# Splitting every group of four states into two pairs, with B and C shared out between TensorE, GpSimd and VectorE

### What does this kernel compute?

```python
xn = layernorm(x)                                   # 8 x 2048 x 1024
def mamba(x):                                       # once forward, once on the flipped sequence
    u, z = split(x @ win.T)                         # 2048 channels each
    u = silu(conv4(u) + bconv)
    dt, B, C = split(u @ wx.T)                      # 64, 16, 16 columns
    delta = softplus(dt @ wdt.T + bdt)
    # per channel and each of 16 states, over 2048 positions:
    h[t] = exp(delta[t] * A) * h[t-1] + delta[t] * u[t] * B[t]
    y[t] = sum over states of h[t] * C[t]
    return ((y + u * Dp) * silu(z)) @ wout.T
s = concat(mamba_f(xn), flip(mamba_b(flip(xn)))) @ wproj.T + bproj
g = silu(relu(xn @ sign(W1).T + b1) @ sign(W2).T + b2)   # ternary weights
out = x + s * g
```

### Which lines change?

Every group is now treated alike. Its first pair of states gets B from TensorE (into PSUM banks 0 and 1) and its decay from ScalarE in `hb`; C is multiplied in by GpSimd. Its second pair gets B from GpSimd in `hb`, its decay in PSUM banks 2 and 3, and C from VectorE. `duT` is doubled. All carries are kept by ScalarE. The diagonals of B are no longer made by ScalarE: each chunk's 512 values per state are stored from `dbc` into the diagonal positions of a zeroed DRAM scratch and loaded back as tiles. The waits of GpSimd on `c_done` and `capped` are dropped, and the background units stand in other places of the programs.

```diff
 def times_b(G):                        # TensorE, was b_of_group0(s, p_)
+    if G >= 1:
+        pe.wait_ge(scanned, 2 * G - 1)
     for k in range(4):
         for n in range(2):
-            i = 8 * p_ + 2 * k + n
-            pe.matmul(out=ps[:, o + n*TC + k*P : ...], lhsT=duT[:, k*P:(k+1)*P],
-                      rhs=diagB_sl(j)[:, i*P:(i+1)*P], ...)
+            i = 2 * k + n
+            pe.matmul(out=ps[:, n*TC + k*P : ...], lhsT=ring(duT, s, 2)[:, k*P:(k+1)*P],
+                      rhs=diagB_sl(j, g)[:, i*P:(i+1)*P], ...)
...
 def decay(G, p_):                      # ScalarE
+    if p_ == 0 and G >= 4:
+        act.wait_ge(y_summed, G - 3)
+    if p_ == 1 and G >= 1:
+        act.wait_ge(scanned, 2 * G)
+    for n in (2 * p_, 2 * p_ + 1):
+        act.activation(out=bank(n) if p_ else ring(hb_sl(G), n, GN), ..., func=AF.Exp)
...
 def times_c(G):                        # VectorE
     dve.wait_ge(scanned, 2 * G + 2)
-    dve.tensor_mul(out=hb_sl(G), in0=hb_sl(G), in1=ring5(Csl, q))
+    dve.tensor_mul(out=hb_half(G, 1), in0=hb_half(G, 1), in1=ring5(Csl, q)[:, 1024:2048])
...
+def times_c(G):                        # GpSimd, was times_c0(s, h_)
+    if carry_out(s):
+        pool.wait_ge(carry_a, keep_no(G))
+    pool.wait_ge(scanned, 2 * G + 1)
+    pool.tensor_mul(out=hb_half(G, 0), in0=hb_half(G, 0), in1=ring5(Csl, q)[:, 0:1024])
...
 # one step of VectorE
     scan(G0, 0)
-    keep_carry(G0 - 1)
     times_c(G0 - 1)
     delta_u(s + 1)
     scan(G0, 1)
     gate(s - 1)
     scan(G0 + 1, 0)
+    times_c(G0)
     scan(G0 + 1, 1)
     scan(G0 + 2, 0)
     times_c(G0 + 1)
     cap(s + 2)
     scan(G0 + 2, 1)
     scan(G0 + 3, 0)
     times_c(G0 + 2)
     scan(G0 + 3, 1)
...
 # one step of GpSimd
-    far(s + 1); carry_in(s + 1)
-    times_b(G0 + 2, 1); add_carry(s, 2, 0, 1)
-    times_c0(s, 0); times_c0(s, 1)
-    times_b(G0 + 3, 0); add_carry(s, 3, 0)
-    pool.wait_ge(c_done, c_no(G0 + 1))
-    pool.wait_ge(capped, s + 1)
-    times_b(G0 + 3, 1); add_carry(s, 3, 1)
-    times_b(G0 + 5, 0)
-    pool.wait_ge(c_done, c_no(G0 + 2))
-    times_b(G0 + 5, 1); add_carry(s + 1, 1, 0, 1)
-    times_b(G0 + 6, 0)
+    times_c(G0 - 1); times_b(G0 + 2)
+    far(s + 1); carry_in(s + 1)
+    times_c(G0);     times_b(G0 + 3)
+    times_c(G0 + 1); times_b(G0 + 4)
+    times_c(G0 + 2); times_b(G0 + 5)
...
 # SyncE
+def store_dg(j, g, n):
+    sp.dma_start(out=dg_diag(g, n), in_=dbc[n0:n0 + 1, o:o + TC], ...)
+def load_d(j, g):
+    sp.dma_start(out=diagB_sl(j, g), in_=dg_tile(g))
```

More of the change, by code:

```diff
@@ L570, in ring5, with diagB_sl, bcast_sl, dg_tile @@
             return t[:, (q % 5) * 2048:(q % 5 + 1) * 2048]
-        def diagB_sl(j):
-            return ring5(Bsl, j * NG)
+        def diagB_sl(j, g):
+            return ring5(Bsl, j * NG + g)[:, 0:1024]
+        def bcast_sl(j, g):
+            return ring5(Bsl, j * NG + g)[:, 1024:2048]
+        def dg_tile(g):
+            return dg_scr[g, 0:P * 1024].rearrange("(p c) -> p c", p=P)
+        def dg_diag(g, n):
+            return dg_scr[g].rearrange("(t c) -> t c", c=1025)[:, 0:1024] \
+                .rearrange("t (k m c) -> m k t c", k=4, m=2)[n, :, :, 0]
         def acx_sl(s):
@@ L631, in taken_out, with d_turn, carry_no, keep_no @@
             e.wait_ge(free[bk], k)
-        def b_no(G, h_):
+        def d_turn(j, g):
+            return 16 * (2 * (j - 1) + g // 2 + 1)
+        def carry_no(G):
             s, g = divmod(G, NG)
-            return 2 * (3 * s + g - 1) + h_ + 1
-        def c_no(G):
+            return NG * fix_no(s) + g + 1
+        def keep_no(G):
             s, g = divmod(G, NG)
[L640 to L646, removed]
+            return NG * out_no(s) + g + 1
         def x_turn(k):
@@ L757, in b_of_group0 @@
                     for n in range(2):
-                        t0 = o + n * TC + first(s)
+                        t0 = n * TC + first(s)
+                        a0 = GN * g + n
                         mm = pe.matmul(out=ps[:, t0:t0 + 1], lhsT=ident[:],
-                                       rhs=acar_sl(s)[:, 2 * p_ + n:2 * p_ + n + 1],
-                                       start=False, stop=True)
+                                       rhs=acar_sl(s)[:, a0:a0 + 1], start=False, stop=True)
                 mm.then_inc(b_product, 1)
@@ L786, in sum_states @@
                               rhs=ring(uring, s, UR), start=True, stop=False).then_inc(dskipped, 1)
-                    pe.wait_ge(c0_done, 2 * s + 2)
-                else:
-                    pe.wait_ge(c_done, c_no(G))
+                pe.wait_ge(pc_done, G + 1)
+                pe.wait_ge(c_done, G + 1)
                 for n in range(GN):
@@ L905, in tensor_program @@
                         turn_x(i, MB)
+                times_b(G0 + 1)
                 if s >= 1:
                     sum_states(G0 - 1)
-                if more:
-                    turn_du(s + 1, coming(s, 14))
                 units(s, 0)
@@ L912, in tensor_program @@
                     delta_in(s + 2)
+                if more:
+                    turn_du(s + 1, None)
+                times_b(G0 + 2)
+                sum_states(G0)
+                total(s, "1")
+                units(s, 1)
                 for a, bk in zip(us, (MU, MB)):
@@ L929, in tensor_program @@
                 total(s, "3")
-                if more:
-                    b_of_group0(s + 1, 0)
+                times_b(G0 + 4)
                 sum_states(G0 + 2)
@@ L1015, in put_dbc @@
                     act.wait_ge(st_bc[j % 2], 32 * (j // 2))
+                if j >= 3:
+                    for g in range(NG):
+                        act.wait_ge(st_dg[g], 32 * (j - 2))
                 act.activation(out=ring(dbc, j, 2)[0:96, :], in_=bank(bk)[0:96, :],
@@ L1020, in put_du @@
                 complete(act, "duT", s)
-                if s >= 1:
-                    act.wait_ge(b_product, 2 * s)
+                if s >= 2:
+                    act.wait_ge(b_product, NG * (s - 1))
                 pb = bank(MU).bitcast(BF16)
                 if j is not None:
-                    act.activation(out=bT[:].rearrange("p (k n) -> p k n", k=4),
+                    act.activation(out=bT.rearrange("p (k n) -> p k n", k=4),
                                    in_=pb[:, TC:TC + 4 * 96].rearrange("p (k n) -> p k n", k=4)
                                    [:, :, RK:RK + NS], func=AF.Copy).then_inc(bT_done, 1)
[L1028 to L1042, removed]
+                act.activation(out=ring(duT, s, 2), in_=pb[:, 0:TC], func=AF.Copy).then_inc(free[MU], 1)
             def delta_exp(s):
@@ L1086, in carry_factor, with decay @@
                                func=AF.Exp, scale=dt0[:, s % 3:s % 3 + 1]).then_inc(acx_done, 1)
-            def decay(G, *ns):
+            def decay(G, p_):
                 s, g = divmod(G, NG)
+                if s >= NSTEP:
+                    return
                 j, et, fwd, c, half = info(s)
-                if g == 0 and ns[0] == 0:
+                if g == 0 and p_ == 0:
                     act.wait_ge(delta_done, s + 1)
                     act.wait_ge(far_set, s + 1)
[L1094 to L1097, removed]
-                    col = half * 256 + et * NS + g * GN + n
[L1099 to L1106, removed]
+                if p_ == 0 and G >= 4:
+                    act.wait_ge(y_summed, G - 3)
+                if p_ == 1 and G >= 1:
+                    act.wait_ge(scanned, 2 * G)
+                elif p_ == 1:
+                    act.wait_ge(free[2], uses[2])
+                    act.wait_ge(free[3], uses[3])
+                for n in (2 * p_, 2 * p_ + 1):
+                    col = half * 256 + et * NS + g * GN + n
+                    act.activation(out=bank(n) if p_ else ring(hb_sl(G), n, GN),
+                                   in_=ring(delta, s, 3), func=AF.Exp,
+                                   scale=A_sb[:, col:col + 1]) \
+                        .then_inc(exp_ps if p_ else exp_hb, 1)
             def keep_carry(G):
-                if carry_out(G // NG):
+                if G >= 0 and carry_out(G // NG):
                     act.wait_ge(scanned, 2 * G + 2)
@@ L1216, in scalar_program @@
                         put_x(i)
-                decay(G0 + 1, 0, 1)
+                decay(G0 + 2, 0)
+                keep_carry(G0)
+                decay(G0 + 1, 1)
+                if s + 2 < NSTEP:
+                    delta_exp(s + 2)
                 if more:
-                    put_du(s + 1, newb)
-                keep_carry(G0)
-                decay(G0 + 1, 2, 3)
+                    put_du(s + 1, None)
                 evac(s, "1")
                 sweep(s, "1")
-                decay(G0 + 2, 0, 1)
-                if s + 2 < NSTEP:
-                    delta_exp(s + 2)
+                decay(G0 + 3, 0)
+                keep_carry(G0 + 1)
+                decay(G0 + 2, 1)
                 evac(s, "1b")
@@ L1242, in scalar_program @@
                         carry_factor(s + 2)
+                sweep(s, "2")
```

(167 more changed lines are left out.)

191 lines of the change are left out of this document (83 added, 108 removed).

### What did one profiled run look like?

How to read it: one execution, slowest core, us unless ns; L and a number is a source line. 1 busy time by engine, 2 the same in 40 slices (tenths; PEclk the granted TensorE clock), 3 DMA queues, 4 the chain that set the end, 5 groups by cost and what they waited for, 6 DMA issues and landing times.

```text
span 3186.7 us, 48595 instructions; the slowest of 8 cores (3161.1 to 3186.7 us)
## 1 busy us (share of the span) xinstructions
PE 2384.1 (75%) x12100; PEld 1081.7 (34%) x12100; DVE 3010.0 (94%) x2003; ACT 2565.4 (81%) x4366; POOL 2383.9 (75%) x1745
## 2 busy tenths in 40 slices
PE   5566777777776677777878878787878878687786
PEld 2222332333332233233333333333333333333332
DVE  4699998999999999999999999999999999999997
ACT  3578998889998999978888888878897777766672
POOL 1478876777777888788887777787788887777773
PEclk9778998899987888789999999999999989898997
DMA  9568776655774545522242222322232243644434
GB/s 192 169 149 193 167 162 163 146 141 156 188 192 118 152 117 146 169 83 89 80 128 85 94 83 84 123 86 88 81 115 87 85 139 102 198 123 159 133 115 129
DMA packets 324302, 415.05 MB, mean 130 GB/s; under 512 B 75456, under 2 KB 249920, under 8 KB 312512
## 3 DMA queue, kind: packets, MB, share of 16 engines
q1 hardware_dynamic: 300288, 376.65, 39.5%
q0 software_dynamic: 22736, 34.90, 7.6%
q10 hardware_dynamic: 1008, 0.40, 0.1%
HBM read 378.35 MB, written 76.81 MB: 143 GB/s over the span
## 4 chain that ended last, share of the span: by engine, by line
DVE 32%; issue 24%; PE 21%; ACT 16%; DMA 4%; DVEq 1%; POOL 1%; SPq 1%; ACTq 0%; POOLq 0%
DVE hb L1318 21%; ACT ps L1105 6%; DVE hb L1337 6%; PE ps L791 4%; PE ps L817 4%; PE ps L669 4%; ACT hb L1105 2%; PE ps L843 2%; DMA wp_scr<-ev 2%; DVE yb L1344 1%; PE ps L752 1%; PE ps L806 1%; PE ps L952 1%; DMA win<-win_sl_f 1%; ACT arena L1152 1%
## 5 line engine op out<-in xcount | busy, mean ns | idle before, releaser
L1529 POOL TENSOR_TENSOR hb<-du,Bsl 128x1024 bf16<-128x1024 bf16 x768 | 1631.4, 2127 | 321.5 <-DVE hb L1337 231.0
L1318 DVE TENSOR_TENSOR_SCAN hb<-ps,hb 128x1024 bf16<-128x1024 f32 x768 | 1716.4, 2272 | 21.7 <-ACT ps L1105 20.9
L1105 ACT ACTIVATE ps<-delta,A_sb 128x512 f32<-128x512 bf16 x1536 | 990.2, 683 | 155.5 <-DVE hb L1318 151.9
L791 PE MATMUL ps<-hb,ident 128*128 128x512 bf16 x2048 | 584.6, 419 | 509.5 <-DVE hb L1337 474.6
L1318 DVE TENSOR_TENSOR_SCAN hb<-hb,ps 128x1024 bf16<-128x1024 bf16 x256 | 580.7, 2268 | 9.9 <-PE ps L752 6.8
L1543 POOL TENSOR_TENSOR hb<-hb,Csl 128x1024 bf16<-128x1024 bf16 x256 | 537.8, 2121 | 36.3 <-ACT hcar L1111 35.6
L1337 DVE TENSOR_TENSOR hb<-hb,Csl 128x2048 bf16<-128x2048 bf16 x384 | 515.0, 1341 | 51.4 <-ACT hcar L1111 33.2
L669 PE MATMUL ps<-xn,win 128*128 128x512 bf16 x1920 | 503.7, 410 | 20.9 <-ACT duT L1028 16.6
L791 PEld LDWEIGHTS ps<-hb,ident 128*128 128x128 bf16 x2048 | 186.9, 102 | 759.8 <-issue 616.8
L1105 ACT ACTIVATE hb<-delta,A_sb 128x512 bf16<-128x512 bf16 x512 | 331.1, 709 | 0.0
L817 PE MATMUL ps<-xn,slab 128*128 128x512 bf16 x1024 | 270.2, 411 | 33.9 <-ACT big L1125 33.9
(11 more groups left out here) (108 smaller groups left out, 2612.6 us busy)
## 6 DMA issues: line engine op xcount, KB each, us to landing
win<-winq SPq DMA_DIRECT2D x208, 256.0 KB, 2.8
arena<-w1t_sl SPq DMA_DIRECT2D x64, 512.0 KB, 6.6
slab<-w1q SPq DMA_DIRECT2D x32, 1024.0 KB, 4.9
arena<-w2t_sl SPq DMA_DIRECT2D x64, 512.0 KB, 5.8
slab<-w2q SPq DMA_DIRECT2D x32, 1024.0 KB, 5.2
slab<-wp_scr SPq DMA_DIRECT2D x24, 1024.0 KB, 5.1
Csl<-bc_scr SPq DMA_DIRECT2D x32, 512.0 KB, 9.1
y_scr<-yb SPq DMA_DIRECT2D x128, 128.0 KB, 2.9
```

Source lines behind the costliest of these rows:

```text
L791: mm = pe.matmul(out=bank(YB), lhsT=ident[:], rhs=ring(hb_sl(G), n, GN), start=False, stop=(g == NG - 1 and n == GN - 1))
L1105: act.activation(out=dst, in_=ring(delta, s, 3), func=AF.Exp, scale=A_sb[:, col:col + 1]).then_inc(exp_done, 1)
L1318: dve.tensor_tensor_scan(out=h, data0=d0, data1=d1, initial=0.0, op0=ALU.mult, op1=ALU.add).then_inc(scanned, 1)
L1529: pool.tensor_mul(out=hb_half(G, h_).rearrange("p (n t) -> p n t", n=2), in0=ring(du, s, 2).unsqueeze(1).broadcast_to([P, 2, TC]), in1=rin ...
```

### How long did it take before?

| | |
|---|---|
| measured time, median of 3 | 3181.79 us (3180.6 to 3188.59) |
| profiled execution, its own time | 3188.27 us |
| profiled execution, span of its slowest core | 3186.7 us |
| VectorE busy | 3010.0 us, 94% |
| ScalarE busy | 2565.4 us, 81% |
| TensorE busy | 2384.1 us, 75% |
| GpSimd busy | 2383.9 us, 75% |
| share of the chain that ended last | VectorE 32%, issue 24%, TensorE 21%, ScalarE 16% |
| one step in the middle (same product at 1507.08 and 1529.51 us) | 22.4 us |

### What happened to the run time?

Run time went up by 15.5%.

The changed kernel takes 3706.72 us (median of 4 runs, 3666.96 to 3742.09) against 3184.02 us (median of 4, 3180.6 to 3188.59); the ratio of undisturbed runs is 1.155, with a 95% interval of [1.147, 1.164]. The profiled execution had a span of 3669.8 us, 483 us more than before.

A forecast was written before the change was run, and what follows sets the result against it. VectorE, busy 94% of the span, was taken to bound the kernel. Saving 1.6 us per step against 2.1 lost gave 0.5 us over 128 steps, some 60 us more: 3240 us, 8 in 10 between 3070 and 3390.

The forecast's parts named there:

- That VectorE sets the pace and loses to GpSimd: VectorE, busy 94% of the span, bounds the kernel; its products and GpSimd's exclude each other, so it waits for GpSimd's.
- The saving of 1.6 us per step, 200 us in all, before any price: On VectorE: C products fall from 4.0 to 2.7 us per step, and a 0.33 us carry cast goes to ScalarE.
- The price of the meetings, 2.1 us per step: VectorE's C waits 0.3 to 0.4 us four times a step; longer in the first group; du and cap can meet GpSimd.
- That the dropped waits opened the way: GpSimd had waited for VectorE's products and the cap, 321 us idle before its products; the change drops those waits.

### Why was the prediction wrong in size, and right in its direction?

The change made the kernel 15.5% slower in undisturbed runs (by the medians of all runs, 3184.0 to 3706.7 us), because GpSimd's C product waits for the group's second scan and the copy of its carry. GpSimd's C and B products, 4.2 us back to back, then lie across VectorE's short products, and the two engines don't run these at the same time: VectorE's C product took a mean of 1.64 us, and 0.66 with nothing in its way. With the first pair's carry copied by GpSimd itself, so that it waits for the first scan alone, the kernel took 3180 us in undisturbed runs; with nothing but the wait for the second scan put back into that kernel, its ratio to the kernel before was 1.130, about 3600 us.

- **That VectorE sets the pace and loses to GpSimd: right.** VectorE was busy 96% of the span after the change. Its C product took 1.64 us instead of 0.66, du (`delta*u`) 1.63 instead of 0.41, the cap 1.66 instead of 0.28. With GpSimd's products cut to a sixteenth and all else kept, the C product took 0.68 us and the kernel 3042.5 us.
- **The saving of 1.6 us per step, 200 us in all, before any price: right.** It took the C products before at their mean of 1.34 us, 4.0 us per step, and the new ones at 0.67. The C products had cost 515 us and would now cost 338 with nothing in their way; with 32 us of casts that is 209 us. Of these, 54 us are old waiting and not work: without a GpSimd product in the way a C product took 1.20 us before. In the two chunks that hand on no carry the kernel is indeed faster, 22.0 us per step against 22.5, and 23.1 against 23.9.
- **The price of the meetings, 2.1 us per step: the step that failed.** It measured 5.7 us (735 us over 128 steps: 502 for C, 156 for du, 77 for the cap). The prediction placed GpSimd's C product from 0.45 to 2.6 us after the second scan and VectorE's wish for its own at 2.2, and charged the 0.3 to 0.4 us between, four times a step, with some more for the first group, du and the cap. That picture held in two of a step's four groups, in 150 of 192 products where a carry is handed on. In the first group it left out VectorE's gating product of 0.66 us, which stands ahead of the scan: VectorE wants its C at 2.7 us, when GpSimd's B has just begun behind its C, and waits 1.9 us for all of it (89 of 96). In the third group ScalarE's copy is late, so GpSimd's C begins a mean of 2.3 us after the scan and not 0.45, and VectorE meets nearly all of it (70 of 96); the prediction had looked for this lateness in the first. In all 196 of 512 C products waited over 1.2 us, and so did 81 of 128 du and 40 of 56 caps. So the prediction priced one overlap of 0.4 us for every group, and a wish 0.4 us later already meets the start of GpSimd's next product.
- **That the dropped waits opened the way: only a part.** The prediction named the waits of GpSimd on VectorE's products and on the cap, which the change drops. Without them the kernel before lost 3.7% (3305.4 us by the median). Waits of this kind, on VectorE's C, du and cap, put into the changed kernel in front of GpSimd's C, took nearly all of the excess away (C at 0.72 us) and yet left it at 3513.2 us, because GpSimd's C came later still: TensorE waited 666 us for it before its sums, VectorE's gate 244 us for those sums. Such waits remove the clash and make GpSimd later still; starting GpSimd one scan earlier took the excess from 735 to 139 us, and TensorE waited 76 us for GpSimd's C.
- **Where the rest of the gain is.** With GpSimd on time, 3180 us is no better than before. Some 139 us of meetings are left, and GpSimd is busy 80% of the span. The first chunk still takes 29.3 us per step, against 25.1 before: VectorE waited 45 us there (157 to 640 us) for TensorE's products by B, and GpSimd stood for 79 us in front of its own weight loads, which wait for TensorE's projections. What that costs was not tried. The 3042.5 us with short GpSimd products are at most what the split could give without meetings, for they lack GpSimd's work as well; no run here reached it with the full work.

The measured meetings follow a rule of the Trainium skill, in "SBUF — State Buffer", section "SBUF: two separate sides": a VectorE operation with two inputs in SBUF shares a port pair with a GpSimd operation that reads SBUF, and one in a mode that takes two ports shares it with any; whichever starts first holds the pair for its whole instruction, and the other is blocked. The trace agrees: VectorE's C product, both inputs in SBUF, took 0.66, 1.07 or 2.54 us by how much of a GpSimd product was left, and a GpSimd B product that was issued while VectorE's C product had its turn took 2.57 us, not 2.12. The scans and the gating product, with one input in PSUM, kept a mean of 2.26 to 2.28 and of 0.66 to 0.69 us in the profile of every run.

### What carries over to other kernels?

Where GpSimd and VectorE share tensor products, look for the stretch of VectorE's program that GpSimd's products don't lengthen (here two scans, 4.4 us) and check that GpSimd's work between two of VectorE's products fits it and starts with it. Over C, du and the cap, 4.2 us of GpSimd work started with the stretch cost a mean of 0.2 us for each VectorE operation, started one scan later 0.8 us, and behind the copy as well 1.1 us. Then look at each place in the program by itself: one more operation of VectorE (here of 0.66 us) can push its product from the end of one GpSimd product to the beginning of the next. A semaphore that is waited for "just for the carry" sets that phase. When an operation gets slower while its shape shrinks and its engine shows no idle time, read how its durations are spread before its waits: here the loss was within the instruction.

### What did the runs show of the hardware that was not expected?

A VectorE product can lose more than one turn. In chunk 0 of the changed kernel, from 345 us (timeline of both engines):

```profile
344.32 2.13 POOL L1531 TENSOR_TENSOR hb<-du,Bsl 128x1024 bf16<-128x1024 bf16 x1
...
345.54 6.23 DVE L1341 TENSOR_TENSOR hb<-hb,Csl 128x1024 bf16<-128x1024 bf16 x1
346.39 0.59 POOL L1503 DMA_DIRECT2D big<-wproj_sl  x1
347.01 2.14 POOL L1555 TENSOR_TENSOR hb<-hb,Csl 128x1024 bf16<-128x1024 bf16 x1
349.09 2.12 POOL L1531 TENSOR_TENSOR hb<-du,Bsl 128x1024 bf16<-128x1024 bf16 x1
351.15 0.59 POOL L1495 DMA_DIRECT2D win<-win_sl_f  x1
```

Its 6.23 us cover the rest of one GpSimd product, a DMA issue of GpSimd and two whole products. The longest C product took 7.7 us. Elsewhere a waiting VectorE product got its turn between two GpSimd products, and it was GpSimd's next that was stretched: 232 B products took 2.3 to 2.6 us. The DMA issue is not needed for a lost turn. Of the 17 waits above 3 us, all in chunks 0 to 2, six had none in their way, as this one:

```profile
507.61 2.12 POOL L1531 TENSOR_TENSOR hb<-du,Bsl 128x1024 bf16<-128x1024 bf16 x1
...
508.44 5.99 DVE L1341 TENSOR_TENSOR hb<-hb,Csl 128x1024 bf16<-128x1024 bf16 x1
509.69 2.12 POOL L1555 TENSOR_TENSOR hb<-hb,Csl 128x1024 bf16<-128x1024 bf16 x1
511.76 2.11 POOL L1531 TENSOR_TENSOR hb<-du,Bsl 128x1024 bf16<-128x1024 bf16 x1
```

Three GpSimd products ran back to back and VectorE's came in between none of them. What decides who gets the turn stays open.
